# Filler matmuls in the passage to the first expert, and the destination biases ahead of the last splits

## The edit

In the first stage VectorE adds the biases of destination tiles 0 and 1 just before the last node tile's remainder is taken instead of after it, and that of tile 2 before the remainder of the source weights instead of after it. In the last stage TensorE gets 32 matmuls whose results nothing reads: each multiplies a 128x128 piece of the first expert's weights with 256 columns of them. 14 come after the transposes of the sums, 14 after the transposes back to nodes, and 4 after the first three transposes of the normalized nodes. They write PSUM banks that later work overwrites.

```diff
--- before.py
+++ after.py
@@ -255,15 +255,17 @@
                     for t in range(LEAD, NT):
                         normalize(t)
                         x_lo(t - 1)
+                        if t == NT - 1:
+                            dve.wait_ge(b_in, 32)
+                            add_bias(0)
+                            add_bias(1)
                     x_lo(NT - 1)
-                    dve.wait_ge(b_in, 32)
-                    add_bias(0)
-                    add_bias(1)
+                    add_bias(2)
                     dve.wait_ge(wab_hi, 2)
                     nc.vector.tensor_tensor(w1ab_hl[1][:, 1], w1ab[:, 1], w1ab_hl[0][:, 1],
                                             ALU.subtract).then_inc(wab_lo, 1)
-                    for t in range(2, NT):
-                        add_bias(t)
+                    add_bias(3)
+                    add_bias(4)
                     dve.wait_ge(w1_split, 1)
                     nc.vector.tensor_tensor(w1_hl[1][:], w1raw[:], w1_hl[0][:], ALU.subtract).then_inc(w1_split, 1)
                     dve.wait_ge(w2_split, 1)
@@ -1356,8 +1358,16 @@
                     for k in range(KF):
                         nc.tensor.transpose(p_aggT[k][1], agg[:, 4, k * P:(k + 1) * P],
                                             ident[0:TP, 0:TP]).then_inc(aggT_psum, 1)
+                    def keep_busy(bank, n):
+
+                        pe.wait_ge(w1e_hi, 1)
+                        for _ in range(n):
+                            nc.tensor.matmul(bank[:, 0:F], w1e[0][0][:, 0, 0:P], w1e[0][0][:, 1, 0:F],
+                                             start=True, stop=True)
+
                     pe.wait_ge(n_in, 16 * 4)
                     nc.tensor.transpose(p_b1T, b1_sb[:], ident[0:NE * KH, 0:NE * KH]).then_inc(b1_psum, 1)
+                    keep_busy(p_a, 14)
                     for t in range(NT):
                         pe.wait_ge(yT_ok, KF * (1 + (t >= ND) + (t >= 4)))
                         if t == ND:
@@ -1375,7 +1385,9 @@
                                                            ident[0:TP, 0:TP])
                             last.then_inc(xnT_psum, 1)
 
+                    keep_busy(p_h[0], 14)
                     transpose_nodes(0, ND)
+                    keep_busy(p_h[3], 4)
 
                     def first_product(i, b, first=False):
                         e = 2 * i + b
```

## The computation

```python
xn = layernorm(x)                                   # 625 x 256
h = concatenate([xn[dst], xn[src], edge_attr], axis=1)
gate = sigmoid(bn(silu(h @ W1f + b1f) @ W2f + b2f, g_int, beta_int))
msg = gate * (silu(h @ W1m + b1m) @ W2m + b2m)
agg = segment_sum(msg, dst)                         # 625 x 256
x = x + relu(xn + bn(agg, g_bn, beta_bn))
xf = layernorm(x)
w = softmax over the top 2 of (xf @ Wg + bg + bias) # else 0
h = relu(einsum('td,edh->teh', xf, W1) + b1)        # 8 experts, 256 -> 512
y = einsum('teh,ehd->ted', h, W2) + b2              # 512 -> 256
x = x + einsum('ted,te->td', y, w)
```

## Where the time went without the edit

| | before |
|---|---|
| time, median of 3 runs | 816.48 us (814.78 to 816.64) |
| the profiled execution: its time, its span | 812.61 us, 810.6 us |
| TensorE matmul busy (PE) | 773.8 us, 95% |
| VectorE (DVE), ScalarE (ACT), GpSimd (POOL) busy | 513.6, 454.2, 456.5 us |
| mean granted TensorE clock | 0.979 |
| DMA, mean | 249 GB/s |

### Its profile

The page is one execution under the profiler, slowest core; times in us unless marked ns, Lnnn a source line. Parts: engine busy times, 40 slices in busy tenths (PEclk is TensorE's granted clock), DMA queues, the critical chain, the costliest instruction groups (busy, mean ns, idle before and its releaser), DMA issues. The chain is left out here.

```text
span 810.6 us, 14531 instructions
## 1 busy us (share of the span) xinstructions
PE 773.8 (95%) x4532; PEld 670.5 (83%) x4533; DVE 513.6 (63%) x893; ACT 454.2 (56%) x805; POOL 456.5 (56%) x389
## 2 busy tenths in 40 slices
PE   4889999999999999999999989999999994999998
PEld 3678888888888888888888778888888884999998
DVE  4358656556555656555655567778787886756654
ACT  3444555544555544555544477777667675746662
POOL 1577777777777777777777434555445454200000
PEclk9899999999999999999999989999999996899999
DMA  7789999999999999999999966666556553003101
GB/s 209 221 294 335 325 331 336 317 340 340 333 341 330 325 331 346 332 337 326 330 331 337 361 250 249 221 240 213 207 207 220 204 174 106 1 27 100 56 26 33
DMA packets 66463, 201.50 MB, mean 249 GB/s; under 512 B 9842, under 2 KB 17586, under 8 KB 66434
## 3 DMA queue, kind: packets, MB, share of 16 engines
q1 hardware_dynamic: 40298, 118.13, 41.3%
q0 software_dynamic: 25024, 81.94, 30.4%
q10 hardware_dynamic: 1112, 1.06, 0.5%
HBM read 155.95 MB, written 45.14 MB: 248 GB/s over the span
## 5 line engine op out<-in xcount | busy, mean ns | idle before, releaser
L120 POOL DMA_INDIRECT pre<-table_dst,idx x157 | 172.5, 1099 | 49.3 <-issue 47.6
L460 POOL DMA_INDIRECT from_src<-table_src,idx x157 | 161.6, 1030 | 48.4 <-issue 47.2
L381 POOL TENSOR_TENSOR hvT_lo<-hv,hvT_hi 128x1024 fp32r<-128x1024 f32 x40 | 99.0, 2475 | 108.4 <-ACT hvT_hi L376 108.4
L577 DVE TENSOR_TENSOR pre<-pre,from_src 128x512 f32<-128x512 f32 (+1 forms) x157 | 98.9, 691 | 71.3 <-DMA from_src<-table_src,idx 71.2
L644 PE MATMUL p_h<-eaT_hi,w_hi 128*128 128x512 f32 (+1 forms) x320 | 135.8, 424 | 1.5 <-DVE eaT_lo L553 1.5
L644 PE MATMUL p_h<-eaT_hi,w_lo 128*128 128x512 f32 (+1 forms) x320 | 126.0, 394 | 0.0
L644 PE MATMUL p_h<-eaT_lo,w_hi 128*128 128x512 f32 (+1 forms) x320 | 125.6, 392 | 0.0
L596 DVE TENSOR_TENSOR h_lo<-h_full,h_hi 128x512 fp32r<-128x512 f32 (+1 forms) x80 | 54.3, 681 | 93.4 <-ACT h_full L523 93.2
L655 PEld LDWEIGHTS p_h<-ident,pre 128*128 128x128 f32 x628 | 77.1, 140 | 23.5 <-DVE pre L577 1.9
L655 PE MATMUL p_h<-ident,pre 128*128 128x128 f32 x628 | 93.1, 272 | 1.4 <-DVE pre L577 1.4
L522 ACT ACTIVATE h_hi<-p_h 128x512 fp32r<-128x512 f32 (+1 forms) x78 | 45.9, 589 | 81.5 <-PE p_h L655 81.5
(11 more groups left out here) (233 smaller groups left out, 1683.4 us busy)
## 6 DMA issues: line engine op xcount, KB each, us to landing
h_val<-hv_st SPq DMA_DIRECT2D x40, 512.0 KB, 4.5
z_gate<-zg_st SPq DMA_DIRECT2D x40, 512.0 KB, 7.6
hv<-h_val SPq DMA_DIRECT2D x40, 512.0 KB, 4.5
gate<-z_gate SPq DMA_DIRECT2D x40, 512.0 KB, 3.4
ea<-in_edge_attr_dram SPq DMA_DIRECT2D x39, 512.0 KB, 6.9
raw<-in_L_ffn_W_dram SPq DMA_DIRECT2D x16, 512.0 KB, 4.5
pre<-table_dst,idx POOLq DMA_INDIRECT x157, 5.7
from_src<-table_src,idx POOLq DMA_INDIRECT x157, 7.3
```

The costliest lines, as they stand in the source:

```text
L120: pool.indirect_dma_start(pre[b][0:n, t, :], None, table_dst, bass.IndirectOffsetOnAxis(ap=idx[b][0:n, t:t + 1], axis=0)).then_inc(got_dst ...
L381: nc.gpsimd.tensor_tensor(hvT_hl[b % 2][1][:], hv[b][:], hvT_hl[b % 2][0][:], ALU.subtract).then_inc(hv_lo, 1)
L460: pool.indirect_dma_start(from_src[b][0:n, t, :], None, table_src, bass.IndirectOffsetOnAxis(ap=idx[b][0:n, T + t:T + t + 1], axis=0)).the ...
L577: nc.vector.tensor_tensor(pre[b][0:n, t, :], pre[b][0:n, t, :], from_src[b][0:n, t, :], ALU.add).then_inc(summed_ok, 1)
```

## Forecast, written ahead of the run

The passage was taken as bound by a chain through ScalarE, VectorE and short transposes, the start by TensorE, nearly always busy. Gains 2.5 + 0.3 + 0.4 - 0.2 = 3.0 us give 813.5 us, range 811.3 to 816.3 us.

## On the chip

The kernel needs nearly the same time, 0.42% less.

The kernel after takes 812.5 us, median, against 815.83 us before (14 executions of each): ratio 0.9958, 95% interval 0.9945 to 0.9971, so 2.4 to 4.5 us faster. One of the 14 after, 873.85 us at a mean granted clock of 0.841, was a slow execution and is left out of the ratio.

A forecast was written before the change was run, and what follows sets the result against it.

The forecast's parts named there:

- The clock: Passage from edge sums to first expert: 32 fillers lift TensorE's granted clock, fallen to 0.50, before the first product.
- What the clock is worth: First expert's first product: first 24 matmuls save 2.5 us, all on the chain; the transposes before them another 0.3 us.
- The delay by the fillers: Passage to the first expert: fillers lie in similar-sized idle stretches; delay at most some 0.3 us, 0.2 us in the sum.
- The biases: At the start, earlier biases let table stores begin sooner; 0.4 us of the first gather's 1.8 us wait reaches the end.
- The way in which it fails: Passage to the first expert: clock falls again before the product, first 24 matmuls take 6.11 us, time about 816.3 us.

## Afterwards

### Why the forecast of 813.5 us was right, and which terms were not

The gain has two causes of about equal size, in two places. The fillers give TensorE its full clock when the first expert's first product starts: alone they made the kernel faster by 0.44% on one chip (6 executions) and by 0.18% on another (12), with 95% intervals of 0.28 to 0.59% and 0.02 to 0.35%. The earlier biases let the first gather of rows start sooner: alone they made it faster by 0.28%, and on one chip the kernel with both was 2.0 us faster, on the mean, than with the fillers alone. One fit over all 86 executions of the kernels with neither, either or both on these two chips puts 2.1 us on the fillers and 1.9 us on the biases, each with a standard error of 0.4 us.

The forecast saw both. Its sum was 3.0 us, 2.6 us from the fillers and 0.4 us from the biases, and the medians differ by 3.3 us. The mechanisms were right, but that the sum came so close is in part luck: the biases were several times too small in it, and the fillers, if anything, too large.

- **The clock, right.** The forecast was that 32 fillers lift the clock before the product. In the trace after, it is 1.00 from 679 us on, where before it was 0.50 until 694 us. Over all timed executions the mean granted clock has the median 0.977 to 0.979 before, 0.977 with the biases alone, 0.977 with 2 fillers in each place, 0.981 with the first 14 alone, and 0.985 to 0.986 wherever all 32 were there. It moves with the fillers and not with the biases. The Trainium skill, page "TensorE: Matmul & The Clock Gate", section "What's actually happening", says that the throttled clock is the default and activity releases it; the trace agrees that activity releases it, with 0.50 until the first fillers run and 1.00 from 679 us on, while they still run.
- **What the clock is worth, wrongly split.** The forecast took 2.5 us from the first 24 matmuls of the product (6.11 us against 3.61 us for the next 24), all of it on the chain that ended last, and 0.3 us from the transposes ahead of them. The 24 did fall, to 3.75 us (688.17 to 691.92 us). But then TensorE is ahead of the last two node tiles, for which VectorE needs until 692 us, and the chain moves to VectorE, so not all of the 2.5 us counts. The passage from the transposes of the edge sums to the second expert's first product still shortened by 2.7 us, from 25.87 to 23.13 us: 0.9 us before the first product starts (13.75 us from the transposes of the sums to it, then 12.83 us), three times the 0.3 us, and 1.8 us from there on. The passage in the trace of before is itself a long one. It took 25.15 us with the biases alone, the same code there, because the clock came back sooner after the product had begun (the 24 in 5.47 us), 25.01 us with two fillers at each place and 24.74 us with the first 14 alone. Against the first two of these the gain is 2.0 us.
- **The delay by the fillers, nil, but with no room to spare.** The forecast charged 0.2 us for them. In the trace after, TensorE still waited at least 0.44 us for another engine behind each group. In an execution with the fillers alone the whole first group ran at half clock and took 3.3 us, as the forecast had it; it ended just as the data of the next transposes came.
- **The biases, mis-sized.** The forecast took 0.4 us, as part of the first gather's 1.8 us wait for the destination table and of TensorE's earlier source rows. With the biases alone the kernel gained 2.2 us (interval 1.3 to 3.3 us). The traces locate about half of it. In the three traced executions with the old order of biases the first gather waits 1.8 to 1.9 us for the table, starts between 27.6 and 28.8 us, and the first gate product of the edge stage starts between 54.5 and 55.9 us. In the five with the new order it waits 1.0 to 1.2 us and starts between 26.2 and 26.8 us, and that product starts between 53.9 and 54.8 us. On the mean the gather starts 1.5 us and the product 1.1 us earlier. VectorE's wait for the first gathered source rows falls on the mean by 1.1 us too (6.2 to 5.1 us), and TensorE's pause of 0.6 us between weight loads, ahead of the last destination tile, is gone in all five. The rest of the 2 us is not located: each trace is one execution, and executions of one kernel differ by more than that.
- **The way in which it fails, real but not the rule.** The forecast named a clock that falls again before the product. With the second and third group of fillers taken out it did: lifted at 681 us, back at 0.50 by 688 us, first 24 matmuls in 5.56 us, 813.42 us. With all fillers but the old order of biases it did once too, in an execution that took 815.37 us where the median was 812.38 us.

That the gain of the fillers comes from anything else about the added matmuls (their place, an early read of the weights) is spoken against by the kernel with 2 fillers at each place: 814.16 us, no faster than the biases alone, with 0.50 granted when the product starts.

### What to carry to other kernels

Where TensorE waits in pieces on a chain of other engines, look at the granted clock at the next dense product: matmuls nobody reads cost nothing while the wait that follows them is still open, also at half clock, where 14 of them took 3.3 us instead of 1.9 us. They pay what the product loses at half clock, up to the point where another engine becomes the limit. One group to lift the clock was not enough here: 3.1 us left idle behind it, and the clock was at 0.50 again; with each idle stretch up to the product filled, it held in three of four traces. And a wait at the very start of the program, where a store must land before the first gather, can be worth more than it shrinks in the waits view: here 0.7 us less of wait, a gather that starts 1.5 us earlier on the mean, and about 2 us of time, half of it located. Time each part alone, because one pair of traces hid this one.

### What the runs showed of the hardware

The granted clock differs between executions of one kernel by more than the change is worth in one passage. In the eight traces, the stretch from 465 to 495 us, the switch between the two edge stages, has a mean granted clock of 0.77 to 0.94, though its code is the same in all of them; at 0.77 the 30 us hold 6.9 us less of full clock, at 0.94 only 1.8 us. The two executions of the kernel with the fillers alone had 0.77 and 0.89 there, a difference of 3.6 us of full clock. This stretch, the start and the passage to the experts are where the clock falls in every kernel traced here. The Trainium skill, page "TensorE: Matmul & The Clock Gate", section "What's actually happening", says that the point of change varies because the window that the chip looks at runs on by itself and does not start anew with the kernel; no run here isolates that.

The clock fell while TensorE worked in pieces, not only when it stood still: at 672 us after, it fell in a stretch whose microseconds were 0.38 and 0.61 busy.
